# A two-layer graph network: the first layer weighs two chunks in one VectorE pass

### What does this kernel compute?

```python
Wh = (h @ W).reshape(n, H, D)
e_i = jnp.einsum('nhd,hd->nh', Wh, a_i)
e_j = jnp.einsum('nhd,hd->nh', Wh, a_j)
e = jax.nn.leaky_relu(e_i[:, None, :] + e_j[None, :, :], 0.2)
mask = (adj_bias == 0.0)[:, :, None]
e = jnp.where(mask, -jnp.inf, e + adj_bias[:, :, None])
alpha = jax.nn.softmax(e, axis=1)
out = elu(jnp.einsum('ijh,jhd->ihd', alpha, Wh).reshape(n, H * D))
x = _layernorm(x + out)
```

### What does the change do?

The ring keeps its size but is laid out as three pairs, with the two chunks of a pair side by side under each head. VectorE weighs a whole pair with one instruction of 4096 elements per partition, after both engines have filled both chunks, and TensorE waits once per pair. The waits on `w_made` count pairs. The order of work of ScalarE and GpSimd stays.

```diff
-        W = sb("W", [P, WR, H, SUP])
+        W = sb("W", [P, WR // 2, H, 2, SUP])
...
-                need(dve, w_made, s * T + 2 * (g - 1))
+                need(dve, w_made, s * PAIRS + (g - 1))
...
-            def weigh(s, c):
-                need(dve, at_act, s * T + (c + 1))
-                need(dve, at_pool, s * T + (c + 1))
-                need(dve, turned, s * PAIRS + (c // 2 + 1))
-                g = gT[c // 2 % 2][:, c % 2, :]
-                w = W[:, c % WR, :, :]
-                dve.scalar_tensor_tensor(out=w, in0=w, scalar=1.0, in1=g.unsqueeze(1).to_broadcast([P, H, SUP]),
+            def weigh(s, g):
+                need(dve, at_act, s * T + (2 * g + 2))
+                need(dve, at_pool, s * T + (2 * g + 2))
+                need(dve, turned, s * PAIRS + (g + 1))
+                w = W[:, g % (WR // 2), :, :, :].rearrange("p h c i -> p h (c i)")
+                dve.scalar_tensor_tensor(out=w, in0=w, scalar=1.0,
+                                         in1=gT[g % 2][:, :, :].rearrange("p c i -> p (c i)").unsqueeze(1).to_broadcast([P, H, 2 * SUP]),
                                          op0=ALU.max, op1=ALU.mult).then_inc(w_made, 1)
...
-                    weigh(s, c)
+                    if c % 2 == 0:
+                        weigh(s, c // 2)
...
             def products(s, g):
+                need(pe, w_made, s * PAIRS + (g + 1))
                 for c in (2 * g, 2 * g + 1):
-                    need(pe, w_made, s * T + (c + 1))
```

More of the change, by code:

```diff
@@ L834, in outer @@
                 for h in range(HA, H):
-                    last = pool.tensor_scalar(W[:, c % WR, h, :], ab[:, b, h, :], F.t[:, c, h:h + 1], 0.0, ALU.mult, ALU.add)
+                    last = pool.tensor_scalar(W[:, c % WR // 2, h, c % 2, :], ab[:, b, h, :], F.t[:, c, h:h + 1], 0.0, ALU.mult, ALU.add)
                 last.then_inc(at_pool, 1)
@@ L907, in outer @@
                 for h in range(HA):
-                    last = act.activation(W[:, c % WR, h, :], ab[:, b, h, :], ACT.Copy, scale=F.t[:, c, h:h + 1])
+                    last = act.activation(W[:, c % WR // 2, h, c % 2, :], ab[:, b, h, :], ACT.Copy, scale=F.t[:, c, h:h + 1])
                 last.then_inc(at_act, 1)
@@ L1017, in products @@
                         half = slice(h % 2 * DH, h % 2 * DH + DH)
-                        last = pe.matmul(acc[h // 2][half, :], V[:, c, h, :], W[:, c % WR, h, :], start=(c == 0), stop=(c == T - 1))
+                        last = pe.matmul(acc[h // 2][half, :], V[:, c, h, :], W[:, c % WR // 2, h, c % 2, :], start=(c == 0), stop=(c == T - 1))
                 if c == T - 1:
@@ L1025, in products @@
                         last = pe.matmul(den[h * 32:(h + 1) * 32, :], F.z[:, c, h:h + 1].to_broadcast([P, 32]),
-                                         W[:, c % WR, h, :], start=(c == 0), stop=(c == T - 1))
+                                         W[:, c % WR // 2, h, c % 2, :], start=(c == 0), stop=(c == T - 1))
                     last.then_inc(mm_done, 1)
```

### Where does the old version spend its time?

How to read it: one execution, slowest core, us unless ns; L and a number is a source line. 1 busy time by engine, 2 the same in 40 slices (tenths; PEclk the granted TensorE clock), 3 DMA queues, 4 the chain that set the end, 5 groups by cost and what they waited for, 6 DMA issues and landing times. The chain is left out here.

```text
span 5039.1 us, 80987 instructions
## 1 busy us (share of the span) xinstructions
PE 4772.5 (95%) x25172; PEld 2381.3 (47%) x25172; DVE 4275.7 (85%) x3135; ACT 4025.3 (80%) x6846; POOL 2888.0 (57%) x3471
## 2 busy tenths in 40 slices
PE   6699999999999999999999999399999999999998
PEld 5122222222222222222222222288888888888887
DVE  5799999999999999999999999377777777777775
ACT  3688888888888898889889888477777777777775
POOL 0789999899899899899899988100000000000001
PEclk9899999999999999999999999699999999999999
DMA  8765555556455555555555543698888888888883
GB/s 205 125 111 98 105 101 109 96 101 114 90 108 107 95 109 102 97 109 98 106 101 105 109 93 72 122 194 163 165 161 154 165 162 162 162 164 165 159 159 63
DMA packets 616538, 628.47 MB, mean 125 GB/s; under 512 B 27648, under 2 KB 603776, under 8 KB 616064
## 3 DMA queue, kind: packets, MB, share of 16 engines
q1 hardware_dynamic: 616064, 622.60, 65.6%
HBM read 605.55 MB, written 16.92 MB: 124 GB/s over the span
## 5 line engine op out<-in xcount | busy, mean ns | idle before, releaser
L783 DVE SCALAR_TENSOR_TENSOR l_W<-l_W,l_gT 128x2048 f32<-128x2048 f32 x1024 | 2286.8, 2268 | 27.9 <-ACT l_W L908 19.7
L1018 PE MATMUL l_acc<-l_W,V 128*64 128x512 f32 x8192 | 1954.1, 608 | 114.9 <-DVE l_W L783 46.5
L1313 PE MATMUL l_acc<-l_x,l_w 128*128 128x257 f32 x8192 | 1782.1, 381 | 45.0 <-DMA l_x<-x_dram 35.1
L1313 PEld LDWEIGHTS l_acc<-l_x,l_w 128*128 128x128 f32 x8192 | 1559.0, 190 | 268.1 <-issue 37.6
L835 POOL TENSOR_SCALAR l_W<-l_ab,fac_t 128x512 f32<-128x512 f32 x2048 | 1386.5, 694 | 123.2 <-PE l_den L1025 118.8
L908 ACT ACTIVATE l_W<-l_ab,fac_t 128x512 f32<-128x512 f32 x2048 | 1316.4, 710 | 160.1 <-PE l_den L1025 157.4
L1018 PEld LDWEIGHTS l_acc<-l_W,V 128*64 128x64 f32 x8192 | 522.2, 137 | 1485.6 <-issue 832.5
L841 POOL TENSOR_TENSOR adj_ring<-adj_ring,l_shown 128x1024 f32<-128x1024 f32 x512 | 1099.1, 2147 | 91.6 <-ACT adj_ring L920 91.6
L1276 ACT ACTIVATE l_w<-l_at,neg_bound,hv 128x512 f32<-128x512 f32 x1024 | 777.7, 806 | 465.5 <-PE l_acc L1313 452.3
L1214 DVE SCALAR_TENSOR_TENSOR l_w<-l_at,l_w 128x1024 f32<-128x1024 f32 x512 | 624.4, 1219 | 455.4 <-ACT l_w L1276 454.3
L1025 PE MATMUL l_den<-l_W,fac_z 128*32 128x512 f32 x8192 | 984.7, 598 | 0.0
(11 more groups left out here) (115 smaller groups left out, 1206.4 us busy)
## 6 DMA issues: line engine op xcount, KB each, us to landing
adj_ring<-in_adj_dram SPq DMA_DIRECT2D x1024, 512.0 KB, 9.0
f_first<-in_adj_dram SPq DMA_DIRECT2D x32, 512.0 KB, 7.3
l_ab<-a_dram SPq DMA_DIRECT2D x64, 256.0 KB, 6.1
f_x_in<-in_x_dram SPq DMA_DIRECT2D x64, 128.0 KB, 4.5
E<-in_x_dram SPq DMA_DIRECT2D x64, 128.0 KB, 10.7
x_dram<-l_y SPq DMA_DIRECT2D x64, 128.0 KB, 1.8
l_x<-x_dram SPq DMA_DIRECT2D x16, 512.0 KB, 16.1
l_xn<-x_dram SPq DMA_DIRECT2D x16, 512.0 KB, 11.3
```

Source lines behind the costliest of these rows:

```text
L783: dve.scalar_tensor_tensor(out=w, in0=w, scalar=1.0, in1=g.unsqueeze(1).to_broadcast([P, H, SUP]), op0=ALU.max, op1=ALU.mult).then_inc(w_m ...
L1018: last = pe.matmul(acc[h // 2][half, :], V[:, c, h, :], W[:, c % WR, h, :], start=(c == 0), stop=(c == T - 1))
L1313: mm = pe.matmul(acc[b][it][:, 0:D + 1], w[:, g % RING, h * SUP + it * P:h * SUP + (it + 1) * P], X1[:, c, :], start=(c == 0), stop=(c == ...
```

### How long did it take before?

| what | us |
|---|---|
| median of three runs | 5041.36 |
| range of the runs | 5038.39 to 5041.68 |
| profiled execution, its own time | 5041.02 |
| span of its trace | 5039.1 |

### Faster or slower?

Slower: a run takes 2.9% more time than it did.

The changed kernel takes 5186.03 us (5183.87 to 5196.74) against 5040.77 us before in the same runs, a ratio of 1.0293 with a 95% interval of 1.0275 to 1.0311: 145 us slower. The forecast was slower, but by 20 us, and the time lies above the range.

The account below looks back on a forecast made before the run. VectorE's weighing was taken to set the pace, TensorE close behind. 5041 us, minus 35 saved, plus 40 at boundaries and 15 for late GpSimd, gave 5061 us; predicted 5060 us, range 5012 to 5105 us.

Parts of the forecast that it names:

- VectorE sets the pace, TensorE close behind: Where the change acts, VectorE's weighing (1,024 chunks at 2,268 ns) bounds the time, two passes and a turning repeating every 5.7 us.
- The saved fixed cost: In VectorE's weighing, one pass's fixed cost per pair goes away: at most 0.09 us, taken as 0.07 us, 35 us over 512 pairs.
- A wait of about 2.6 us at the boundary of two sweeps: The next sweep's first pair waits for slots of the last pair but one: 2.6 us at 15 boundaries, 40 us.
- 9.5 and 7.1 us: At a sweep's end: 9.5 us from weighing through numerators, denominators and GpSimd's work, against 7.1 us of work VectorE has meanwhile.
- Inside a sweep three pairs of slots leave about 3 us of slack: Inside a sweep, the ring's slots come free later, but about 3 us of slack remains.
- 15 us for the times when GpSimd is late after its epilogue steps: GpSimd, which also carries the masks, should run late now and then after small epilogue steps, adding 15 us.

### Why the forecast had the direction and not the size

The main cause of the 145 us is in the middle of a sweep: waits of VectorE, ScalarE and GpSimd for one another, about 140 us in all. A sweep is one block of destination rows; its epilogue (normalising and what follows) is worked off during the next sweep, and its boundary is where the next one starts. VectorE weighs all through a sweep, and four times it takes reciprocals that ScalarE needs to normalise the sweep before; two of these, at chunks 18 and 40, stood between the two passes of a pair. The diff puts one pass of 4.4 us where two of 2.2 us stood, and so puts them behind the whole pair; and it makes the pass wait for both chunks. ScalarE, which runs its program in order, stands still for the reciprocal with the next filling and the next exponential behind it; VectorE then waits for that filling, and GpSimd for that exponential. With the two reciprocals put ahead of the pass and nothing else changed, the kernel took 5074.31 us, 112 us less. In the kernel before, the late reciprocals alone cost 63 us and the wait for both chunks alone 78 us.

Point by point:

- VectorE sets the pace, TensorE close behind: right. TensorE follows, and its idle time behind the weighing grew from 46.5 to 283.1 us.
- The saved fixed cost, forecast as 0.07 us a pair and 35 us: about right. A pair of chunks without a wait went from 5.73 to 5.67 us, and the busy time of the weighing fell by 29.8 us. The Trainium skill, in "VectorE: DVE Perf Modes", section on the TRN2 errata, says that VectorE's operations on SBUF pay a fixed extra cost per instruction, which weighs less the larger the operand. The trace agrees: 2,268 ns for 2,048 elements and 4,408 ns for 4,096 leave 128 ns that don't grow with size. But of these only 0.06 us was to be had, since two passes in a row took 4.46 us and not twice 2.27 us: they already overlapped by 0.08 us.
- A wait of about 2.6 us at the boundary of two sweeps, 40 us in all: right in mechanism and nearly in size, though the two figures that it was taken from, 9.5 and 7.1 us, leave 2.4 us. At ten boundaries the first pair took 8.6 us instead of 5.7 us; at the five others, where VectorE had already waited for ScalarE, it grew only from 9.8 to 10.7 us. The mean is 2.3 us a sweep, about 35 us. Moving two masks of GpSimd out of the chain from TensorE's last denominators to the first pass took about 25 us off the kernel with early reciprocals, each measured against the kernel before in its own runs.
- "Inside a sweep three pairs of slots leave about 3 us of slack", with 15 us for the times when GpSimd is late after its epilogue steps: this is the step that failed. The 3 us stood on no row of the trace, and the 15 us were almost ten times too small. The step counted when slots come free, and not what else the order of an engine's program ties together. The new waits in the middle of a sweep are 9.4 us, about 140 us in all. The slack that mattered was that of the loop VectorE's reciprocal, ScalarE's normalising, its filling and exponential, GpSimd's mask and filling, VectorE's pass; a shift of about 2.2 us at either of the two places that were tested, the reciprocal or the filling that the pass needs, is already paid for in part.

The sum with measured terms: 15 sweeps with 9.4 us in the middle are 141 us; 15 boundaries with 2.3 us, and the 0.06 us that four pairs there save against it, are 38 us; 512 pairs save 31 us. 141 + 38 - 31 = 148 us, against 145 us measured. That this is so close is partly chance: in the two traces the first layer is 152 us longer (3124.5 against 2972.6 us), and the set-up ahead of it, which no edit touches, was 7 us shorter.

That the direction came out is in part luck. The two terms that were about right, 38 us at the boundaries and 31 us saved, leave only 7 us; the clear loss comes from the waits in the middle of a sweep, for which the forecast had 15 us and no late reciprocal.

What stays open: even with early reciprocals and both masks moved the kernel is at 1.0020 times before, so the single pass gains nothing in the end. Of its rest, pairs 18 and 25 (6.1 to 6.2 us instead of 5.7 to 5.8 us) and the five boundaries with a late ScalarE are seen and were not taken apart. The part of TensorE's later release, which now comes once per pair, was not measured alone; the late reciprocal and the wait for both chunks make 8.5 of the 9.4 us in the middle of a sweep when each is measured alone and the two are added. That the two costs draw on one slack is argued from their equal waits, not shown by itself.

### What carries over to other kernels?

When two instructions are fused, look for what stood between them in the engine's program: a short operation that another engine waits for moves behind the whole, and an engine that runs in order carries its wait to everything it feeds. Check the slack at the places where epilogue work of an earlier block runs, not in the steady state; here a pair without a wait won 0.06 us, and the boundary and two stretches of each sweep lost over 11 us. If the fused form is wanted, put such short operations ahead of it.

### What did the hardware show unexpectedly?

At five of the fifteen boundaries, those where a loop over two sweeps starts again, ScalarE begins the next filling late. In the changed kernel's timeline no engine accounts for it:

```profile
1723.15 2.56 ACT L909 ACTIVATE l_W<-l_ab,fac_t 128x512 f32<-128x512 f32 x4 [8.72 <-issue]
```

The kernel before has it too, with VectorE waiting 3.94 us behind it; a sweep with it takes 189.0 us instead of 184.9 us:

```profile
1658.69 2.56 ACT L908 ACTIVATE l_W<-l_ab,fac_t 128x512 f32<-128x512 f32 x4 [8.80 <-PE l_den L1025]
1660.14 4.49 DVE L783 SCALAR_TENSOR_TENSOR l_W<-l_W,l_gT 128x2048 f32<-128x2048 f32 x2 [3.94 <-ACT l_W L908]
```

The denominators named there don't explain it: GpSimd needs the same ones for its filling of that chunk and began it at 1652.48 us, 6.2 us earlier. That the loop's jump back costs this is a guess from where it stands. The traces of both kernels fit it: in each of the five waits a queue that the profile marks as one for instructions (q14) has two transfers of 8,192 bytes, which start 3.9 to 4.7 us and 2.2 to 2.4 us before the filling does; at the ten other boundaries it has none in the 9 us before. GpSimd's program jumps back at the same boundaries, and its wait before the first filling is as long as at the others (3.50 us; 3.48 us at 1467.58 us). The Trainium skill, in "Runtime: NRT & Kernel Launch", section on instruction fetch mechanics, says that a taken branch to code outside the engine's small instruction window has to wait for its instructions to be fetched; that would fit, but no run here changed the loop, so the cause isn't shown.
